# An eight-core linear-attention and RWKV-style block: two weights multiplied at the start from plain float32 loads, exp(k) transposed by DMA, and the product with x placed 14 steps behind

## The diff under test

- P = Wv Wo is computed first. Both weights come in float32 by plain loads on SyncE's queue, and ScalarE and VectorE cast them in SBUF. Half of Wv's product (4 of 8 row groups, all 8 banks) follows the arrival of 8 pieces; the second half comes after it. ScalarE and VectorE share the copies of P to SBUF.
- The first window of x and all of Wk also come by plain float32 loads behind them, cast by ScalarE and VectorE.
- The TensorE transposes of exp(k) and their ScalarE copies are gone; SyncE issues one DMA transpose a step instead (128 x 512 bf16, 64 of them). There are 16 buffers for the transposed tiles instead of 2.
- K'x stands 14 steps behind K instead of 2, so the phase has 14 steps of K alone at its start and 14 of K'x alone at its end.
- The casting loads of x and Wq are laid out in blocks of whole rows in HBM, and x in natural layout is loaded in two pieces a window. Of the weights only Wq is loaded by a casting load during the first phase; W_r, W_k and W_v follow behind the first load of x for the q products.

```diff
--- before.py
+++ after.py
@@ -17,7 +17,7 @@
 NW = N // T
 NT = T // 128
 NS = NW * NCH
-P_STEP = 32
+LAG = 14
 CTX_SCALE = 0.125 / 1024.0
 EPS = 1e-5
 KB = 1024
@@ -30,15 +30,16 @@
     def dram_in(name, shape):
         return nc.dram_tensor(name, shape, F32, kind="ExternalInput").ap()
 
-    xT_h = dram_in("xT", [D, N])
-    x_h = dram_in("x", [N, D])
-    wq_h = dram_in("wq", [D, D])
-    wk_h = dram_in("wk", [D, D])
-    wavT_h = dram_in("wavT", [D, D])
-    wo_h = dram_in("wo", [D, D])
-    wrT_h = dram_in("wrT", [D, D])
-    wkT_h = dram_in("wkT", [D, D])
-    wvT_h = dram_in("wvT", [D, D])
+    xT_h = dram_in("xT", [NW, 8, 128, T])
+    x_h = dram_in("x", [NW, NT, 128, D])
+
+    wk_h = dram_in("wk", [128, 8 * D])
+    wq_h = dram_in("wq", [32, 128, 256])
+    wavT_h = dram_in("wavT", [128, 8 * D])
+    wo_h = dram_in("wo", [128, 8 * D])
+    wrT_h = dram_in("wrT", [8, 128, D])
+    wkT_h = dram_in("wkT", [8, 128, D])
+    wvT_h = dram_in("wvT", [8, 128, D])
     bo_h = dram_in("bo", [D])
     mur_h = dram_in("mur", [D])
     muk_h = dram_in("muk", [D])
@@ -73,7 +74,12 @@
     xt = [bf(f"xt{i}", 144 + 8 * i, 8 * T) for i in range(2)]
     p_sb = bf("p_sb", 160, 8 * D)
     kx = [bf(f"kx{i}", 176 + i, T) for i in range(8)]
-    kn = [bf(f"kn{i}", 184 + i, T) for i in range(2)]
+    kn = [bf(f"kn{i}", 184 + i, T) for i in range(16)]
+
+    xt_f = [f32(f"xt_f{i}", 4 * i, 2 * T) for i in range(4)]
+    wa_f = [[f32(f"wa_f{h}{i}", 48 + 16 * h + 2 * i, 512) for i in range(8)] for h in range(2)]
+    wk_f = [f32(f"wk_f{c}", 48 + 4 * c, D) for c in range(8)]
+    wo_f = [f32(f"wo_f{i}", 96 + 4 * i, D) for i in range(8)]
 
     xw = [f32(f"xw{i}", [96, 112, 80][i], NT * D) for i in range(3)]
     xr = [bf(f"xr{i}", [128, 168.25][i], 8 * T) for i in range(2)]
...
@@ -195,19 +208,12 @@
     def kf_bank(m):
         return [0, 1, 6, 7][m % 4]
 
-    def k_bank(s):
-        return s if s < 8 else s % 2
-
-    def t_bank(s):
-
-        return s % 2 if s < 8 else 2 + s % 2
-
 
     def sync_program(e):
         def load_x(w):
             for t in range(NT):
                 e.dma_start(out=xw[w % 3][:, t * D:(t + 1) * D],
-                            in_=x_h[w * T + t * 128:w * T + (t + 1) * 128, :]
+                            in_=x_h[w, t]
                             ).then_inc(l_xw[w % 3], 16)
 
         def store(w):
@@ -216,13 +222,39 @@
                 e.dma_start(out=out_h[w * T + t * 128:w * T + (t + 1) * 128, :],
                             in_=xw[w % 3][:, t * D:(t + 1) * D]).then_inc(sto[w % 3], 16)
 
-        e.wait_ge(kmm, 16)
+        for h in range(2):
+            for i in range(8):
+                e.dma_start(out=wa_f[h][i][:],
+                            in_=wavT_h[:, (8 * h + i) * 512:(8 * h + i + 1) * 512]
+                            ).then_inc(l_wa[h][i], 16)
+                if h == 0:
+                    e.dma_start(out=wo_f[i][:], in_=wo_h[:, i * D:(i + 1) * D]
+                                ).then_inc(l_wo[i], 16)
+        for i in range(4):
+            e.dma_start(out=xt_f[i][:].rearrange("p (i n) -> p i n", i=2),
+                        in_=xT_h[0, 2 * i:2 * i + 2].rearrange("i p n -> p i n")).then_inc(l_first[i], 16)
+        for c in range(8):
+            if c % 4 == 0:
+                e.wait_ge(cwa, 8 * (c // 4 + 1))
+            e.dma_start(out=wk_f[c][:], in_=wk_h[:, c * D:(c + 1) * D]).then_inc(l_wk[c], 16)
+        def k_transpose(s):
+            e.wait_ge(kex, s + 1)
+            if s >= 16:
+                e.wait_ge(gmm, 2 * (s - 15))
+            e.dma_start_transpose(out=kn[s % 16][:].rearrange("p (t d) -> p t d", t=NT),
+                                  in_=kx[s % 8][:]).then_inc(ktr[s % 8], 16)
+
+        for s in range(32):
+            k_transpose(s)
         e.dma_start(out=mur[:], in_=mur_h.rearrange("(c p) -> p c", p=128),
                     allow_slow_non_contiguous=True).then_inc(lsm, 16)
         e.dma_start(out=muk[:], in_=muk_h.rearrange("(c p) -> p c", p=128),
                     allow_slow_non_contiguous=True).then_inc(lsm, 16)
         e.dma_start(out=bo_b[:], in_=bo_h.rearrange("(o d) -> o d", o=1).to_broadcast([128, D])
                     ).then_inc(lsm, 16)
+        for s in range(32, NS):
+            k_transpose(s)
+
         def transpose_q(w):
             if w:
                 e.wait_ge(umm, 8 * w)
@@ -256,26 +288,19 @@
 
     def gpsimd_program(e):
         def load_xt(w):
-            e.dma_start(out=xt[w % 2][:].rearrange("p (c n) -> p c n", c=8),
-                        in_=xT_h.rearrange("(c p) n -> p c n", p=128)[:, :, T * w:T * (w + 1)]
-                        ).then_inc(l_xt[w % 2], 16)
+            e.dma_start(out=xt[w % 2][:].rearrange("p (i n) -> p i n", i=8),
+                        in_=xT_h[w].rearrange("i p n -> p i n")).then_inc(l_xt[w % 2], 16)
 
         def load_xn(w):
-            e.dma_start(out=xn[w % 2][:].rearrange("p (t d) -> p t d", t=NT),
-                        in_=x_h.rearrange("(a p) d -> p a d", p=128)[:, NT * w:NT * (w + 1), :]
-                        ).then_inc(l_xn[w % 2], 16)
+            for h in range(2):
+                c = slice(512 * h, 512 * (h + 1))
+                e.dma_start(out=xn[w % 2][:].rearrange("p (t d) -> p t d", t=NT)[:, :, c],
+                            in_=x_h[w].rearrange("t p d -> p t d")[:, :, c]).then_inc(l_xn[w % 2], 16)
 
         def load_w(dst, src, done):
-            e.dma_start(out=dst[:].rearrange("p (k m) -> p k m", k=8),
-                        in_=src.rearrange("(k p) m -> p k m", p=128)).then_inc(done, 16)
-
-        for i in range(8):
-            e.dma_start(out=xt[0][:, i * T:(i + 1) * T], in_=xT_h[i * 128:(i + 1) * 128, 0:T]
-                        ).then_inc(l_first[i], 16)
-            e.dma_start(out=wk[:, i * D:(i + 1) * D], in_=wk_h[i * 128:(i + 1) * 128, :]
-                        ).then_inc(l_first[i], 16)
-        load_xn(0)
-        load_xt(1)
+            e.dma_start(out=dst[:].rearrange("p (i d) -> p i d", d=src.shape[2]),
+                        in_=src.rearrange("i p d -> p i d")).then_inc(done, 16)
+
         e.memset(id_b[:], 1.0).then_inc(ini, 1)
         e.memset(id_f[:], 1.0).then_inc(ini, 1)
         e.memset(mhalf[:], -0.5).then_inc(ini, 1)
@@ -284,32 +309,27 @@
                         channel_multiplier=1).then_inc(ini, 1)
         e.affine_select(id_f[:], id_f[:], [[-1, 128]], ALU.is_equal, 0.0, base=0,
                         channel_multiplier=1).then_inc(ini, 1)
-        load_xn(1)
+        e.wait_ge(l_wk[5], 16)
+        load_xt(1)
+        load_xn(0)
         for w in range(2, NW):
             e.wait_ge(kmm, 8 * (w - 1))
             load_xt(w)
-            e.wait_ge(gmm, 16 * (w - 1))
-            load_xn(w)
-            if w == 2:
-                load_w(wavT, wavT_h, l_wav)
-                load_w(wo, wo_h, l_wo)
-            elif w == 4:
+            if w == 3:
                 load_w(wq, wq_h, l_wq)
-                load_w(wv2, wvT_h, l_wv2)
-            elif w == 5:
-                e.wait_ge(pmm, 16)
-                load_w(wr, wrT_h, l_wr)
-            elif w == 6:
-                load_w(wk2, wkT_h, l_wkf)
+            if w >= 3:
+                e.wait_ge(gmm, 16 * (w - 2))
+            load_xn(w - 1)
+        e.wait_ge(gmm, 16 * (NW - 2))
+        load_xn(NW - 1)
 
         def load_xq(w):
             if w == 0:
                 e.wait_ge(kmm, 8 * (NW - 1))
             else:
                 e.wait_ge(qmm, NT * w)
-            e.dma_start(out=xq[:].rearrange("p (c n) -> p c n", c=8),
-                        in_=xT_h.rearrange("(c p) n -> p c n", p=128)[:, :, T * w:T * (w + 1)]
-                        ).then_inc(l_xq, 16)
+            e.dma_start(out=xq[:].rearrange("p (i n) -> p i n", i=8),
+                        in_=xT_h[w].rearrange("i p n -> p i n")).then_inc(l_xq, 16)
 
         def rstd1(w):
             e.wait_ge(vv1, w + 1)
@@ -325,6 +345,10 @@
                             ALU.mult).then_inc(pw2, 1)
 
         load_xq(0)
+        e.wait_ge(pmm, 16)
+        load_w(wr, wrT_h, l_wr)
+        load_w(wk2, wkT_h, l_wkf)
+        load_w(wv2, wvT_h, l_wv2)
         load_xq(1)
         rstd1(0)
         load_xq(2)
...
-            for i in range(8):
-                e.wait_ge(l_first[i], 32)
-                for c in range(8):
-                    m = e.matmul(bank(c), wk[:, i * D + 128 * c:i * D + 128 * (c + 1)],
-                                 xt[0][:, i * T:(i + 1) * T], start=(i == 0), stop=(i == 7))
-                    if i == 7:
-                        m.then_inc(kmm, 1)
-
         def k_step(s):
             w, c = s // 8, s % 8
-            if c == 0:
+            if w == 0:
+                e.wait_ge(cwk, c + 1)
+            elif c == 0:
                 e.wait_ge(l_xt[w % 2], xt_loaded(w))
-            if s < 10:
-                e.wait_ge(tev, s - 1)
+            if s == 0:
+                e.wait_ge(pea, 5)
+            elif s == 1:
+                e.wait_ge(pev, 5)
+            elif s == 2:
```

(225 more changed lines are left out.)

1 line of the change is left out of this document (removed).

## The computation

```python
q = softmax(x @ Wq, axis=-1)            # over the 1024 channels
k = softmax(x @ Wk, axis=-2)            # over the 4096 tokens
ctx = k.T @ (x @ Wv) * 0.125            # 1024 x 1024
y = (q @ ctx) / 1024 @ Wo + bo
h = layernorm(x + y)
h_prev = h shifted by one token (zeros first)
xr = mu_r * h + (1 - mu_r) * h_prev
xk = mu_k * h + (1 - mu_k) * h_prev
f = sigmoid(xr @ W_r.T) * (relu(xk @ W_k.T) ** 2 @ W_v.T)
out = layernorm(h + f)
```

## The kernel as it stood

| | before |
|---|---|
| time, median | 941.36 us |
| the profiled execution | 940.31 us |
| its span on the slowest core | 938.8 us |
| TensorE busy | 888.8 us (95%) |
| VectorE, ScalarE, GpSimd busy | 597.3, 378.0, 60.7 us |
| chain that ended last, by engine | PE 86%, DVE 4%, DMA 4%, issue 3% |
| mean granted TensorE clock, slowest core | 0.986 |
| loads that cast, all of the kernel | 39.85 MB written, 32.0% of 16 DMA engines' span |
| HBM read, written | 97.00, 16.78 MB |

### One profiled run, no edit

One profiled execution on the slowest core, in us unless ns is written; L12 is line 12 of the kernel. 1 busy time (PEld: TensorE's weight loads), 2 busy tenths in 40 slices (PEclk: granted clock), 3 DMA queues, 4 the chain that ended last, 5 costly groups with the idle time before them and its releaser, 6 DMA issues.

```text
span 938.8 us, 13698 instructions; the slowest of 8 cores (934.2 to 938.8 us)
## 1 busy us (share of the span) xinstructions
PE 888.8 (95%) x4416; PEld 424.3 (45%) x4416; DVE 597.3 (64%) x1004; ACT 378.0 (40%) x825; POOL 60.7 (6%) x94
## 2 busy tenths in 40 slices
PE   4599999999999989899999999999999999989995
PEld 1244444444444434445445445445444444435442
DVE  0366660466666276767767768778767777776754
ACT  0334443344444302536426425435434444417442
POOL 5010010010000000000100100100000000000000
PEclk9899999999999999899999999999999999999998
DMA  9979999399531951400560470380190281012022
GB/s 126 143 106 156 135 138 162 38 148 150 72 45 23 178 158 33 58 1 1 71 199 1 57 214 1 44 225 1 35 201 34 24 197 50 17 30 90 1 90 90
DMA packets 73668, 83.19 MB, mean 89 GB/s; under 512 B 37632, under 2 KB 54016, under 8 KB 73600
## 3 DMA queue, kind: packets, MB, share of 16 engines
q0 software_dynamic: 28368, 39.85, 32.0%
q1 hardware_dynamic: 45232, 42.48, 16.8%
HBM read 97.00 MB, written 16.78 MB: 121 GB/s over the span
## 4 chain that ended last, share of the span: by engine, by line
PE 86%; DVE 4%; DMA 4%; issue 3%; POOL 1%; ACT 1%; SPq 1%; ACTq 0%; DVEq 0%; POOLq 0%
PE pd L389 12%; PE pd L526 12%; PE pd L492 12%; PE pd L471 11%; PE pd L361 10%; PE pd L556 10%; PE pd L545 10%; PE pd L508 3%; PE pd L404 3%; DMA wk_sb<-wk 2%; PE pd L372 2%; DMA xw<-x 1%; PE pd L438 1%; DVE xw L876 1%; ACT kx L620 1%
## 5 line engine op out<-in xcount | busy, mean ns | idle before, releaser
L389 PE MATMUL pd<-xn,kn 128*128 128x512 bf16 x512 | 122.7, 384 | 4.2 <-ACT kn L630 4.2
L492 PE MATMUL pd<-m_sb,qT 128*128 128x512 bf16 x512 | 116.8, 388 | 7.4 <-ACT qn L664 3.4
L545 PE MATMUL pd<-wr_sb,xr 128*128 128x512 bf16 x512 | 120.9, 379 | 0.0
L556 PE MATMUL pd<-wv_sb,ka 128*128 128x512 bf16 x512 | 120.9, 379 | 0.0
L471 PE MATMUL pd<-wq_sb,xq 128*128 128x512 bf16 x512 | 112.3, 379 | 1.0 <-DVE xw L847 1.0
L526 PE MATMUL pd<-xk,wk_sb 128*128 128x512 bf16 x512 | 112.0, 379 | 0.0
L361 PE MATMUL pd<-xt,wk_sb 128*128 128x512 bf16 x448 | 105.7, 379 | 0.0
L792 DVE SCALAR_TENSOR_TENSOR g_acc<-g_acc,al,pd 128x512 f32<-128x512 f32 x112 | 83.5, 747 | 14.8 <-PE pd L389 1.7
L713 ACT ACTIVATE th<-pd 128x512 f32<-128x512 f32 x64 | 38.4, 600 | 130.5 <-PE pd L545 130.5
L775 DVE TENSOR_REDUCE nmt<-pd 128x1 f32<-128x512 f32 x56 | 38.7, 691 | 80.3 <-PE pd L361 80.3
L630 ACT ACTIVATE kn<-pd 128x512 bf16<-128x512 bf16 x64 | 38.1, 598 | 112.0 <-PE pd L372 112.0
(11 more groups left out here) (79 smaller groups left out, 966.8 us busy)
## 6 DMA issues: line engine op xcount, KB each, us to landing
xw<-x SPq DMA_DIRECT2D x32, 512.0 KB, 7.7
out<-xw SPq DMA_DIRECT2D x32, 512.0 KB, 5.4
xn<-x POOLq DMA_DIRECT2D x8, 1024.0 KB, 11.8
xq<-xT POOLq DMA_DIRECT2D x8, 1024.0 KB, 12.5
xt<-xT POOLq DMA_DIRECT2D x7, 1024.0 KB, 23.0
wk_sb<-wk POOLq DMA_DIRECT2D x8, 256.0 KB, 14.1
wavT_sb<-wavT POOLq DMA_DIRECT2D x1, 2048.0 KB, 23.8
wo_sb<-wo POOLq DMA_DIRECT2D x1, 2048.0 KB, 37.4
```

Source lines behind the costliest of these rows:

```text
L389: m = e.matmul(bank(4 + 2 * (s % 2) + h), kn[s % 2][:, t * 128:(t + 1) * 128], xn[w % 2][:, t * D + 512 * h:t * D + 512 * (h + 1)], start= ...
L492: m = e.matmul(bank(2 + h), qT[:, d * T + 128 * t:d * T + 128 * (t + 1)], m_sb[:, d * D + 512 * h:d * D + 512 * (h + 1)], start=(d == 0), ...
L545: m = e.matmul(bank(4 + j % 2), xr[w % 2][:, k * T + 128 * t:k * T + 128 * (t + 1)], wr[:, k * D + 512 * h:k * D + 512 * (h + 1)], start=( ...
L556: m = e.matmul(bank(6 + j % 2), ka[:, k * T + 128 * t:k * T + 128 * (t + 1)], wv2[:, k * D + 512 * h:k * D + 512 * (h + 1)], start=(k == 0 ...
```

## Timing with the edit

New time over old: 0.9948, so faster.

| | before | after |
|---|---|---|
| time, median | 941.16 us | 936.28 us |
| ratio to before, 95% interval | | 0.9948 [0.9937, 0.9959] |
| span of the profiled execution, slowest core | 938.8 us | 935.4 us |
| q products start | 292.4 us | 276.6 us |
| TensorE's wait in the product M (for VectorE's copy) | 4.4 us | 15.6 us |

The times are medians of eight runs before and nine after (the 941.36 us ahead is from the first two of the eight). The starts and waits in the table are those of the slowest core of each profiled run.

What follows compares the result with a forecast made beforehand. TensorE was taken to bound the first phase: 249 us of work and about 16 of waiting end it near 267 us, 25 earlier; less 6 given back leaves 19, so 922.5 us, 8 times in 10 between 911 and 940.

Steps and rivals of the forecast that it cites:

- the end of the first phase at 267 us: First phase, up to the q products: forecast to end near 267 us instead of 292.6, 25 us earlier.
- the gain at the start: First 55 us, where TensorE waits for casting loads: nearly all of 29 us idle or low clock, about 16 staying.
- gave back 6 us behind the phase: 6 us deducted for low clock in the load-bound product, small strided loads, and three weights falling onto loads of x.
- the 19 us forecast: Whole kernel: the phase ending 25 us earlier, less 6 us given back, leaves 19 us gained.
- the three weights falling onto the loads of x: After the first phase: W_r, W_k and W_v meet loads of x where TensorE already waits; part of the 6 us.
- the small loads: Small strided loads standing in the transposes' queue at step 32; part of the 6 us given back.
- The transposes of exp(k) on TensorE: First phase: four transposes take 0.22 us a step, 14 us over sixty-four steps, which the change removes.
- Plain float32 loads were expected at 330 GB/s: Start: Wv, Wo, first x and Wk, 14.7 MB, take about 45 us at 330 GB/s, from about 3 us on.
- the DMA transposes of exp(k) would cost a few us at most: First phase: DMA transposes land in 3 us alone, 12 at worst, so stalls cost at most a few us.
- The feared way to a slower kernel: 64 DMA transposes under casting loads hold up exp(k) by its ring of 8: 32 us, ending near 955; slower 0.09.
- The first K'x was expected at 65 to 70 us: Start: after about 15 us of casting loads K'x starts at 65 to 70 us, with 14 K steps possible before.
- 16 us of waiting left: First phase: with 52 us of TensorE work possible before the first K'x, about 16 us of waiting stay.

## Afterwards

### Why the prediction had the way right and the size wrong

**The main cause.** The first phase did get shorter, by 15.9 us (q products at 276.6 us instead of 292.4), and 12.3 us of that were lost right behind it. Three casting weight loads, 6.3 MB in bf16, were still running until 305.2 us. Beside them (286 to 299 us) the four DMA transposes of q got 14% of the DMA engines and took 28.3 us to issue instead of 13.4; the loads of x for the residual, which stand behind them on the same queue, went out at 311.4 us, as late as before the change; VectorE waited for x with the copies for the product M behind it; TensorE stood for 15.6 us instead of 4.4. With nothing but those loads of x put ahead of the transposes, the kernel took 921.25 us (0.9787 of before, against 0.9948), and with nothing but the weights issued after the loads of x, 925.8 us (0.9829). Both bring TensorE's wait down to 3 us.

Two terms of the forecast were mis-sized. It put the end of the first phase at 267 us, and it came at 276.6: the gain at the start was put too high by 9 to 10 us. And it gave back 6 us behind the phase, where 12.3 went. Together that is the difference between the 19 us forecast and the 3.4 us by which the span fell.

**The step that failed behind the phase: what the weights cost there.** The prediction saw the three weights falling onto the loads of x, but gave 6 us to them, a low clock and the small loads together. Measured, the stretch grew by 12.3 us. The prediction named the loads of x and had no term for what stands ahead of them on their queue: DMA transposes that hardly move beside casting loads, so that the loads of x are issued late. Sharing the bandwidth costs x too, but less: with x first, beside the same weights, a load of x took up to 28.1 us to land instead of 11.5, and still landed 12 us earlier, at 312.5 us. The waiting also brought the clock down: it was 0.50 (the lower level, 1.2 GHz) from 318 to 325 us, after TensorE had gone idle at 310.9 us, and the 16 matmuls behind the wait took 6.03 us, against 3.61 with x first.

**That the loads were moved is only half of it.** The kernel before, with its three weights moved to the same place, lost nothing (ratio 1.0006). There they land at 308.3 us, 17 us after the start of the q products, when the last transpose of q is due anyway. In the changed kernel the phase ends 14 us earlier than in that run, but the transfer ends only 3 us earlier, 28.6 us after the q products' start. A gain ahead of a transfer that doesn't get shorter is given back at the next wait for it; this last step is read from the two traces and was not tried by an edit of its own.

**Steps that held.** The transposes of exp(k) on TensorE were priced at 14 us in all; one step of K and K'x went from 3.68 to 3.45 us, and 64 times 0.22 us is 14. Plain float32 loads were expected at 330 GB/s, and that held nearly; they moved 313 GB/s from 9 to 50 us (this stretch of the changed kernel: busy of each engine, granted clock, DMA share, GB/s):

```profile
9.00:50.00 41.00, 34.08 (x143) 14.02 (x144) 12.46 (x20) 17.80 (x29) 0.00 (x0) 1.00 0.99 313
```

That the DMA transposes of exp(k) would cost a few us at most also held, though not for the landing time assumed: they landed in 9.8 us (median) and 18.2 us at worst, where the sum had 3 us and at worst 12 from the old kernel's transposes of q. That is still within the eight steps (27.6 us) after which a buffer of exp(k) is written again, and TensorE's K'x waited 0.2 us in the whole phase. The feared way to a slower kernel, exp(k) held up by its ring of eight buffers, did not come in this kernel; it did when the three weights ran inside the phase as well and the small loads of mu and bo stood among the transposes (12.3 us of wait, 941.45 us). With those small loads moved behind the last transpose 0.6 us of it was left on the slowest core (923.27 us).

**The step that failed at the start, the larger of the two: x was to load while the K steps ran.** The first K'x was expected at 65 to 70 us, with 16 us of waiting left; it came at 79.4 us, with 27.7 us left (276.7 less 249 of work). The waiting of the old kernel's phase was 29 us, so the start gave 2 us, not 11 to 13 (249 and 16 make 265, the forecast said 267). The sum had the casting load of the second window of x overlap with the K steps, but the last six of the 14 need just that x. In the trace of the changed kernel they stand in a row: the load is issued at 52.2 us when the sixth piece of Wk is in, lands 13.7 us later after TensorE has waited 4.9 us, and the six K steps that then run take 13.4 us at a mean granted clock of 0.78, where 10.5 is the full speed. With nothing but this load issued 6 us earlier, beside the last pieces of Wk, the kernel took 928.94 us, 0.0044 less in the ratio (4 us, with the intervals 2 to 6); the low clock vanished on the slowest core, and its q products started at 268.9 us, near the 267 forecast.

**The sum.** 14 us from the transposes and 2 from the start make 16; 12 go behind the phase; 3.4 us of the span are left (938.8 to 935.4), 4.9 us by the ratio. Forecast were 14 from the transposes, 11 from the start and 6 given back, for 19.

The page of the Trainium skill "DMA: Bandwidth & Descriptors", section "Queues, rings and completion order", says that each of the 16 DMA engines takes turns between the queues that have work, a packet at a time. The trace agrees as far as it shows: from 286 to 299 us the casting queue had 1000 packets with 2.02 MB and the transposing queue 879 packets with 0.23 MB, so nearly equal turns, but nine times the bytes for one of them. With the loads of x put first, SyncE's queue had 549 packets with 1.99 MB in the same stretch beside 545 casting packets with 1.10 MB: equal turns again, but packets of x are large (3.6 KB on average, those of the transposes 0.26 KB), so x moved where the transposes hardly did. It was not so in every stretch: from 297 to 302 us, in the kernel before with its weights loaded late, it was 384 packets to 166, and the traces do not show whether a queue had packets ready all the time. The same page of the Trainium skill also has each engine consume a queue's entries in their order; the loads of x lost their time one step ahead of that, in the issuing, as SyncE had no load of x out before it was through with the fourth transpose at 311.2 us.

What stays open: why some DMA transposes are issued in 1.5 us under casting loads and others in up to 12.3 us. That those of q are twice as large is not the reason alone: the median of those of exp(k) is 1.5 us, but they took up to 6.7 us beside the casting loads of x at the start of the phase (58 to 68 us), and up to 12.2 us in the run with all the weights inside the phase and the small loads moved behind it. The landings were slow there as well (15.4 to 24.8 us). What decides between 1.5 us and 12 no run shows.

### What to carry to other kernels

When a stage gets shorter, list the transfers that run across its end: those don't get shorter, and what waits behind them takes back the gain. On a queue that works in order, put the load that an engine needs first ahead of the transfers that are slow beside others, even if its turn in the program comes later; here that alone was worth 1.6% in the ratio, give or take 0.6. And keep small strided loads away from the middle of a queue that a pipeline depends on.

### What was not expected of the hardware

- DMA transposes are starved by casting loads on another queue: in the changed kernel they moved 0.23 MB in 13 us (14% of the engines) beside them, and in the kernel before with its weights loaded late 0.57 MB in 4 us when the casting was nearly through.
- The starving reaches the queue itself: the issue of one transpose took up to 12.3 us where 1.2 us is the median of all 32 transposes of q, so everything behind it is late as well.
- A casting load of 1 MB took 13.7 us beside the ends of plain loads and the first transposes, and 2 MB took 24.0 us in the kernel before (W_r, behind 1 MB of x) but 31.6 us in the changed one, behind 2 MB of x.
- Three small loads (two of 4 KB in strides, one of 512 KB) held the queue for 11 us in the changed kernel and for 20 us when a casting weight load ran beside them.
